# Causal attention: three PSUM banks for the maxima, one for the weighted sum, and the sum's transpose placed before the last maximum of a round

## The chip, the cores and the metric

The kernel runs on one core of a Trainium2 chip. Its engines each work through a queue of their own, in order: TensorE (PE in the profile; PEld is its loading of weights), VectorE (DVE), ScalarE (ACT), GpSimd (POOL) and SyncE (SP), which issues transfers. Engines wait for one another at semaphores. The metric is the device time of one execution in microseconds (us); the time of the kernel before is the median of three runs.

## The reference

The input is x of shape (8, 512, 128), with 16 heads of 8 features. Four layers follow one another: a Hopfield attention, a causal attention with a mixture of experts, a state-space layer with a feed-forward part, and the second layer once more. The change touches the causal attention alone, which therefore runs twice:

```python
scores = jnp.einsum('bhqd,bhkd->bhqk', q, k) / jnp.sqrt(jnp.float32(HD))
scores = jnp.where(causal, scores, -jnp.inf)
attn = jax.nn.softmax(scores, axis=-1)
y = jnp.einsum('bhqk,bhkd->bhqd', attn, v)
```

## The kernel before

`attention` (line 771 on) works on quads of four heads: 8 batches of 4 quads, 32 quads in a layer. For each quad the row maxima come first, since they are subtracted inside the matmul that makes the scores. TensorE writes queries against keys into a PSUM bank (`maximum`, L944, and for pairs of heads a matmul that adds the causal mask, L948), and VectorE reduces the bank to maxima. That is done twelve times in a quad, here called m0 to m11: m0 to m3 take two heads each (VectorE L1048; m0 and m1 are 128x256, m2 and m3 128x512), m4 to m7 one head with 384 keys, and m8 to m11 one head with 512 keys (VectorE L1052, a custom operation and a short read of its accumulator). Then TensorE turns the quad's maxima (`turn`, L956), VectorE casts them (`turned`, L1063), and SyncE shifts them into a row of the queries (`shift`). The twelve maxima and the turn are called a round here.

Later the scores are made in six units u0 to u5 (`scores`, L972), ScalarE takes exponentials (L922), GpSimd zeroes the future (L907), and TensorE multiplies by the values in four products, one for each block of 128 keys (`product`, L986), into a bank `o_ps`. VectorE transposes that bank to tokens (`to_tokens`, L1069), inverts the denominators (`invert`, L1073), divides (`divide`, L1078), and, once in four quads, transposes the batch's result (`to_features`, L1085).

PSUM has eight banks, all in use: four for scores (two tiles of two banks), two for the weighted sum (`o_ps`, by the quad's parity) and two for the maxima (`m_ps`, in turn: bank number `use(g, n) % 2`, where `use` counts 13 uses a quad, the turn being the 13th).

The order on each engine is written out by hand. TensorE, in quad i, runs the products of quad i, the scores of i and i+1, and the maxima of i+2. Its order in one quad is: turn of i+1, m0, scores u3, m1, product 0, m2, scores u4, m3, m4, product 1, m5, scores u5, m6, m7, product 2, m8, scores u0 of the next quad, m9, scores u1, m10, product 3, m11, scores u2. VectorE in the same time runs the cast, m0 to m3, the transpose to tokens of the quad before, m4, m5, the inversion, m6, the division, m7 to m9, in every fourth round the transpose to features, m10 and m11. TensorE may write a bank of maxima when VectorE has counted up `m_read` for its last use. A round ends with TensorE's turn, which needs m11, and the next begins with the cast of what the turn made.

At the start of a layer (the ramp), the rounds of the first two quads run with no scores or products beside them, and the third beside quad 0.

Of the kernel before, what the change touches and what calls it, by code (L numbers as in the profile page):

```python
# [22 lines left out]
P = 128  # L23
B, S, D = 8, 512, 128
NT = S // P
# [745 lines left out]
def attention(nc, name, v, q_stack, k_stack, wt, spread):  # L771
# [5 lines left out]
    with Scope(nc, name) as sc:  # L777
# [9 lines left out]
        ramp, masked_m = sc.sb("ramp", [P, S]), [sc.sb(f"masked_m{i}", [P, S], BF16) for i in range(2)]  # L787
        s_ps = [sc.ps(f"s{i}", [P, 2, S]) for i in range(2)]
        o_ps = [sc.ps(f"o{i}", [P, S]) for i in range(2)]
        m_ps = [sc.ps(f"m{i}", [P, S]) for i in range(2)]  # L790
# [15 lines left out]
        M_AHEAD = 2  # L806
# [14 lines left out]
        def use(i, n):  # L821

            return (TURN + 1) * i + n

# [10 lines left out]
        with nc.Block() as block:  # L835
# [92 lines left out]
            def _(pe):  # L928
# [4 lines left out]
                def maximum(b, g, n):  # L933

                    i, r, (heads, qt) = b * QUADS + g, g % RING, TOPS[n]
                    keys = (qt + 1) * P
                    if n == 0:
                        pe.wait_ge(ld[r], LOADS * 16 * (b + 1))
                    pe.wait_ge(m_read, M_AHEAD + use(i, n) - 2 + 1)
                    m = m_ps[use(g, n) % 2]  # L940
                    pair = len(heads) == 2
                    for k, j in enumerate(heads):
                        at, to = slice(TILE * (j % 2), TILE * (j % 2 + 1)), k * keys
                        mm = pe.matmul(m[:, to:to + keys], qs[r][at, j // 2, qt * P:(qt + 1) * P],  # L944
                                       ks[r][at, j // 2, 0:keys], start=(k == 0), stop=not pair, skip_group_check=True)
                    if pair:
                        diagonals = m[:, 0:2 * keys].rearrange("p (k c) -> p k c", c=keys)[:, :, qt * P:keys]
                        mm = pe.matmul(diagonals, identb[:, :], future[:, :].unsqueeze(1).to_broadcast([P, 2, P]),  # L948
                                       start=False, stop=True, skip_group_check=True)
                    mm.then_inc(m_done, 1)  # L950

                def turn(b, g):

                    i = b * QUADS + g
                    pe.wait_ge(m_read, M_AHEAD + use(i, TURN))
                    pe.transpose(m_ps[use(g, TURN) % 2][0:4 * NT, 0:P],  # L956
                                 top[g % 2][:, :, :, :].rearrange("p a j t -> p (a j t)"), ident).then_inc(m_done, 1)
# [18 lines left out]
                def product(b, g, kb):  # L976

                    i, lo = b * QUADS + g, kb * P
                    if kb == 0:
                        pe.wait_ge(NM.sem, NM.at(i - 2, "tok"))  # L980
                        pe.wait_ge(valued, i + 2)
                    pe.wait_ge(masked, NU * (AHEAD + i) + READY[kb])
                    for j in range(4):
                        u = [u for u in range(NU) if UNITS[u] in ((kb, j // 2), (kb, None))][0]
                        p = heads_of(pr_of(g, u), u)[:, j % 2, j // 2 if UNITS[u][1] is None else 0, :]
                        mm = pe.matmul(o_ps[g % 2][32 * j:32 * j + ONES, lo:S], vq[g % 2][:, kb, j, :], p,  # L986
# [41 lines left out]
            def _(dve):  # L1028
# [13 lines left out]
                def maximum(b, g, n):  # L1042
# [3 lines left out]
                    m = m_ps[use(g, n) % 2]  # L1046
# [3 lines left out]
                    else:  # L1050
                        dve.nop(nofuse=True)
                        dve.tensor_tensor_reduce(out=masked_m[n % 2][:, 0:keys], in0=m[:, 0:keys], in1=ramp[:, S - keys:S],  # L1052
# [4 lines left out]
                def turned(b, g):  # L1057
# [5 lines left out]
                    dve.tensor_copy(topt[g % 2][:, :], m_ps[use(g, TURN) % 2][0:4 * NT, 0:P]).then_inc(m_read, 1)  # L1063

                def to_tokens(b, g):
# [3 lines left out]
                    dve.transpose(tok[:, :, :].rearrange("p a m -> p (a m)"), o_ps[g % 2][:, :]).then_inc(*NM("tok"))  # L1069
# [17 lines left out]
                def quad(b, g, ahead):  # L1087

                    steps = {3: to_tokens, 5: invert, 6: divide}
                    if g + 1 == QUADS:  # L1090
                        steps[9] = to_features
                    if ahead or g + LEAD + 1 == QUADS:
                        turned(*later(b, g, LEAD))
                    for n in range(TURN):
                        if ahead:
                            maximum(*later(b, g, LEAD + 1), n)
                        if n in steps:
                            steps[n](b, g)

                dve.wait_ge(ready, 5)  # L1100
                for g in range(LEAD + 1):
                    if g:
                        turned(0, g - 1)
                    for n in range(TURN):
                        maximum(0, g, n)
                quads(dve, quad, LEAD + 1)
# [1442 lines left out]
```

## Time and profile before

| | |
|---|---|
| time before, median of 3 runs | 2931.57 us (2928.54 to 2933.2) |
| profiled execution, its own time | 2935.86 us |
| its span in the trace | 2934.1 us |
| PE / DVE / ACT / POOL busy in the span | 69% / 71% / 43% / 27% |
| the two causal attentions, from first to last instruction of the maxima | 902.5 us to 2697.2 us, with other layers between |

The profile is of one execution. Busy time is the union of an engine's instructions; "idle before" is the time that an engine stood still just ahead of an instruction, with the instruction that ended it. The granted clock is TensorE's, where 1.00 is 2.4 GHz and 0.50 is 1.2 GHz.

### The profile page before, as it was taken

What the parts mean: (1) busy time and instruction counts of PE and PEld (TensorE: products, weight loads), DVE (VectorE), ACT (ScalarE), POOL (GpSimd) and SP (SyncE); (2) the same over time, 40 slices, a digit from 0 to 9 for tenths busy, and PEclk for the clock granted to TensorE, in tenths of its full rate; (3) what the DMA queues carried; (4) which work ended last, traced back from release to release, by engine and by line L of the source; (5) the groups of instructions that cost most, each with busy time, mean ns of one, the idle gap of its engine ahead of it and who ended that gap; (6) DMA issues with size and microseconds to landing.
All of it is one profiled execution on the core that took longest, in us unless ns stands there. A gap on an engine that the chain in (4) does not pass through costs nothing. (4 is left out here: it accounts for less than half of the span.)

```text
span 2934.1 us, 44199 instructions
## 1 busy us (share of the span) xinstructions
PE 2016.4 (69%) x10762; PEld 685.1 (23%) x10762; DVE 2076.1 (71%) x4301; ACT 1270.3 (43%) x1555; POOL 802.7 (27%) x992
## 2 busy tenths in 40 slices
PE   4479999998666888861226767676676578887622
PEld 2221222221232222241211111111122222222421
DVE  6527777778576878757257889898945767886671
ACT  5758999995432545400014333333223325554000
POOL 2200000000131333310225666666611312333102
PEclk8689999999877999955657777777688779998555
DMA  4322112111142111120300000000001411111203
GB/s 149 91 72 65 56 56 59 53 43 32 43 115 55 46 42 45 35 90 0 105 0 0 1 0 0 0 0 0 0 0 38 125 48 44 47 42 33 86 0 104
DMA packets 131987, 133.56 MB, mean 46 GB/s; under 512 B 18240, under 2 KB 120768, under 8 KB 131648
## 3 DMA queue, kind: packets, MB, share of 16 engines
q1 hardware_dynamic: 130624, 129.95, 15.1%
q0 software_dynamic: 1280, 2.62, 0.3%
q8 instruction: 38, 0.62, 0.1%
q14 instruction: 45, 0.37, 0.0%
HBM read 68.80 MB, written 57.02 MB: 43 GB/s over the span
## 5 line engine op out<-in xcount | busy, mean ns | idle before, releaser
L584 ACT ACTIVATE h_pr<-h_s 128x1024 f32<-128x1024 f32 x512 | 498.0, 1022 | 112.1 <-PE h_s L623 100.9
L922 ACT ACTIVATE layer_attn_pr<-layer_attn_s 128x1024 f32<-128x1024 f32 (+2 forms) x384 | 327.5, 881 | 344.5 <-PE layer_attn_s L972 344.2
L677 DVE TENSOR_REDUCE h_top<-h_m 128x1 f32<-128x512 f32 x512 | 333.7, 681 | 103.4 <-PE h_m L600 102.5
L2310 POOL TENSOR_TENSOR all_v<-ss_st,ss_c_sb 128x512 f32<-128x512 f32 x256 | 345.3, 1351 | 214.3 <-DVE ss_st L2247 213.0
L907 POOL TENSOR_SCALAR_AFFINE_SELECT layer_attn_pr<-layer_attn_pr 128x256 f32<-128x256 f32 (+1 forms) x384 | 185.5, 483 | 502.7 <-ACT layer_attn_pr L922 502.5
L1052 DVE CUSTOM_DVE_ANT_0 layer_attn_masked_m<-layer_attn_m,layer_attn_ramp 128x384 bf16<-128x384 f32 (+1 forms) x512 | 303.6, 614 | 20.1 <-PE layer_attn_m L944 13.1
L944 PE MATMUL layer_attn_m<-layer_attn_ks,layer_attn_qs 64*128 64x128 bf16 (+3 forms) x1024 | 283.2, 321 | 49.3 <-DVE layer_attn_top L1052 37.0
L2247 DVE TENSOR_TENSOR_SCAN ss_st<-ss_decay,ss_u 128x512 f32<-128x512 f32 x256 | 310.2, 1212 | 0.0
L636 PE MATMUL h_o<-h_pr,h_vq 128*32 128x512 f32 x2048 | 273.6, 606 | 0.7 <-ACT h_pr L584 0.5
L2015 PE MATMUL ss_u<-ss_stack,ss_spread 96*128 96x512 bf16 x256 | 117.4, 471 | 177.9 <-DVE ss_st L2247 177.8
L623 PE MATMUL h_s<-h_qs,h_ks 64*128 64x512 bf16 x1024 | 221.9, 384 | 6.9 <-ACT h_pr L584 5.6
L1048 DVE TENSOR_REDUCE layer_attn_top<-layer_attn_m 128x2 f32<-128x256 f32 (+1 forms) x256 | 143.0, 560 | 103.5 <-PE layer_attn_m L948 98.2
L2239 DVE TENSOR_TENSOR ss_u<-ss_fb,ss_u 128x512 f32<-128x512 f32 x256 | 174.4, 684 | 58.5 <-PE ss_u L2015 57.2
L986 PE MATMUL layer_attn_o<-layer_attn_pr,layer_attn_vq 128*32 128x512 f32 (+3 forms) x2048 | 202.7, 469 | 4.3 <-POOL layer_attn_pr L907 4.0
L600 PE MATMUL h_m<-h_ks,h_qs 64*128 64x512 bf16 x512 | 189.7, 380 | 18.7 <-DVE h_top L677 18.3
L972 PE MATMUL layer_attn_s<-layer_attn_qs,layer_attn_ks 64*128 64x512 bf16 (+3 forms) x1024 | 179.0, 315 | 10.6 <-ACT layer_attn_pr L922 10.4
L565 POOL COPY h_vq<-all_v 128x128 f32<-128x128 f32 (+1 forms) x64 | 18.6, 293 | 538.2 <-PE h_o L636 538.1
L944 PEld LDWEIGHTS layer_attn_m<-layer_attn_ks,layer_attn_qs 64*128 64x128 bf16 x1024 | 86.0, 95 | 300.8 <-DVE layer_attn_top L1052 167.4
L623 PEld LDWEIGHTS h_s<-h_qs,h_ks 64*128 64x128 bf16 x1024 | 52.9, 93 | 257.6 <-ACT h_pr L584 224.0
L2025 PE MATMUL ss_y_ps<-all_v,space_wt_s 128*32 128x512 f32 x512 | 103.5, 894 | 5.7 <-POOL all_v L2310 4.8
L2146 ACT ACTIVATE ss_stack<-ss_m_ps 96x512 bf16<-96x512 f32 x64 | 37.8, 590 | 142.9 <-PE ss_m_ps L2006 142.9
L2015 PEld LDWEIGHTS ss_u<-ss_stack,ss_spread 96*128 96x128 bf16 x256 | 25.7, 102 | 312.8 <-DVE ss_st L2247 261.7
(347 smaller groups left out, 3080.6 us busy)
## 6 DMA issues: line engine op xcount, KB each, us to landing
layer_attn_qs<-stack_q SPq DMA_DIRECT2D x128, 98.0 KB
h_ks<-stack_k SPq DMA_DIRECT2D x128, 96.0 KB
stack_q<-layer_prep_q_part SPq DMA_DIRECT2D x96, 128.0 KB, 2.3
stack_k<-layer_prep_k_part SPq DMA_DIRECT2D x96, 128.0 KB, 2.3
layer_attn_ks<-stack_k SPq DMA_DIRECT2D x128, 96.0 KB
expert_planes<-layer_experts_in_zeros SPq DMA_DIRECT2D x16, 512.0 KB, 3.0
h_qs<-stack_q SPq DMA_DIRECT2D x64, 98.0 KB
stack_q<-hp_q_part SPq DMA_DIRECT2D x48, 128.0 KB, 2.3
```

The lines of the kernel that those rows point to most:

```text
L584: act.activation(pr[2 * (p % 2) + p2][:, :, :], s_ps[p2][:, :, :], ACT.Exp, scale=1.0)\
L600: pe.matmul(m_ps[(g + n) % 2][:, :], qs[SECOND][q[1]][at, j // 2, qt * P:(qt + 1) * P], ks[SECOND][q[1]][at, j // 2, :], start=True, stop= ...
L623: mm = pe.matmul(s_ps[p2][:, par, :], ks[k][g][at, p2, kb * P:(kb + 1) * P], qs[k][g][at, p2, :], start=True, stop=True)
L636: mm = pe.matmul(o_of(g, c, k)[32 * j:32 * j + ONES, :], vq[parity(g, c, k)][:, kb, j, :], pr[2 * (p % 2) + j // 2][:, j % 2, :], start=(k ...
L677: dve.tensor_reduce(top[g % 2][:, j % 2, j // 2, qt:qt + 1], m_ps[(g + n) % 2][:, :], AX.X, ALU.max, negate=True).then_inc(m_read, 1)
L907: pool.affine_select(out=diag, in_=diag, compare_op=ALU.is_ge, fill=0.0, base=0, pattern=pattern, channel_multiplier=-1).then_inc(masked, 1)
L922: act.activation(pr_of(g, u)[:, :, 0:w], s_ps[u % 2][:, :, 0:w], ACT.Exp, scale=SCALE)\
L944: mm = pe.matmul(m[:, to:to + keys], qs[r][at, j // 2, qt * P:(qt + 1) * P], ks[r][at, j // 2, 0:keys], start=(k == 0), stop=not pair, ski ...
L986: mm = pe.matmul(o_ps[g % 2][32 * j:32 * j + ONES, lo:S], vq[g % 2][:, kb, j, :], p, start=(kb == 0), stop=(kb == NT - 1), skip_group_chec ...
L1052: dve.tensor_tensor_reduce(out=masked_m[n % 2][:, 0:keys], in0=m[:, 0:keys], in1=ramp[:, S - keys:S], scale=-1.0, scalar=3e38, op0=ALU.add ...
L2247: dve.tensor_tensor_scan(out=st[j % STATES][:, :], data0=decay[f][:, :], data1=u_ps[BANK[j]][:, :], initial=0.0, op0=ALU.mult, op1=ALU.add ...
L2310: pool.tensor_tensor(hc[j % HC], st[j % STATES][:, :], c_sb[f][:, :], ALU.mult)\
```

## The change

The bank that the weighted sum gives up goes to the maxima. Step n of a round now uses bank `n % 3`, counted anew in each round, and the turn (n = 12) uses bank 0; `bank_read` gives the use that must have been read before. VectorE's transpose to tokens moves from behind m3 of the next round to between m10 and m11 of the same one; the inversion moves from behind m5 to behind m1, the division from behind m6 to behind m2, and the transpose to features from behind m9 to behind m4. The scratch tile `masked_m` has three buffers in place of two. The diff, cut to its core:

```diff
-        o_ps = [sc.ps(f"o{i}", [P, S]) for i in range(2)]
-        m_ps = [sc.ps(f"m{i}", [P, S]) for i in range(2)]
+        o_ps = sc.ps("o_ps", [P, S])
+        m_ps = [sc.ps(f"m{i}", [P, S]) for i in range(3)]
...
-        M_AHEAD = 2
+        M_AHEAD = 3
...
+        def bank_of(n):
+
+            return m_ps[n % 3]
+
+        def bank_read(i, n):
+
+
+            before = n - 3 if n >= 3 else max(k for k in range(TURN + 1) if k % 3 == n % 3) - (TURN + 1)
+            return M_AHEAD + use(i, before) + 1
...
-                    pe.wait_ge(m_read, M_AHEAD + use(i, n) - 2 + 1)
-                    m = m_ps[use(g, n) % 2]
+                    pe.wait_ge(m_read, bank_read(i, n))
+                    m = bank_of(n)
...
-                    pe.transpose(m_ps[use(g, TURN) % 2][0:4 * NT, 0:P],
+                    pe.transpose(bank_of(TURN)[0:4 * NT, 0:P],
...
-                        pe.wait_ge(NM.sem, NM.at(i - 2, "tok"))
+                        pe.wait_ge(NM.sem, NM.at(i - 1, "tok"))
...
-                    steps = {3: to_tokens, 5: invert, 6: divide}
+                    steps = {1: invert, 2: divide}
                     if g + 1 == QUADS:
-                        steps[9] = to_features
+                        steps[4] = to_features
...
                         if n in steps:
                             steps[n](b, g)
+                        if n == 10 and (ahead or g + 1 < QUADS):
+                            to_tokens(*later(b, g, 1))
```

What stands in a row on the engines shows where the change acts. On TensorE, at the start of a round in the loop of the second layer (m0 and m1 are PSUM banks of the maxima, qs and ks queries and keys, s scores), before:

```order
L956 MATMUL layer2_attn_m0<-all_wt,layer2_attn_top0 16x128 [waits layer2_attn_m_read]
L939 ISA [waits layer2_attn_loaded3]
L944 MATMUL layer2_attn_m1<-layer2_attn_ks3,layer2_attn_qs3 128x128 [waits layer2_attn_m_read]
L944 MATMUL layer2_attn_m1<-layer2_attn_ks3,layer2_attn_qs3 128x128
L948 MATMUL layer2_attn_m1<-layer2_attn_future,layer2_attn_identb 128x256
```

And in the changed kernel, at the same place:

```order
L966 MATMUL layer2_attn_m0<-all_wt,layer2_attn_top0 16x128 [waits layer2_attn_m_read]
L949 ISA [waits layer2_attn_loaded3]
L954 MATMUL layer2_attn_m0<-layer2_attn_ks3,layer2_attn_qs3 128x128 [waits layer2_attn_m_read]
L954 MATMUL layer2_attn_m0<-layer2_attn_ks3,layer2_attn_qs3 128x128
L958 MATMUL layer2_attn_m0<-layer2_attn_future,layer2_attn_identb 128x256
```

The order is the same, but the turn and the matmuls of step m0 behind it now write one bank, where before they wrote two.

On VectorE, at the start of a round (topt is the cast of the turned maxima, top the maxima, tok the tokens), before:

```order
L1063 CAST layer2_attn_topt0<-layer2_attn_m0 16x128 [waits layer2_attn_shift0]
L1045 ISA
L1048 TENSOR_REDUCE layer2_attn_top1<-layer2_attn_m1 128x2 [waits layer2_attn_m_done]
L1045 REGISTER_ALU
L1048 TENSOR_REDUCE layer2_attn_top1<-layer2_attn_m0 128x2 [waits layer2_attn_m_done]
L1045 REGISTER_ALU
L1048 TENSOR_REDUCE layer2_attn_top1<-layer2_attn_m1 128x2 [waits layer2_attn_m_done]
L1045 REGISTER_ALU
L1048 TENSOR_REDUCE layer2_attn_top1<-layer2_attn_m0 128x2 [waits layer2_attn_m_done]
L1067 ISA
L1068 REGISTER_ALU [waits layer2_attn_weighed]
L1069 STREAM_TRANSPOSE layer2_attn_tok<-layer2_attn_o0 128x512 [waits layer2_attn_norm]
```

And in the changed kernel:

```order
L1073 CAST layer2_attn_topt0<-layer2_attn_m0 16x128 [waits layer2_attn_shift0]
L1055 ISA
L1058 TENSOR_REDUCE layer2_attn_top1<-layer2_attn_m0 128x2 [waits layer2_attn_m_done]
L1055 REGISTER_ALU
L1058 TENSOR_REDUCE layer2_attn_top1<-layer2_attn_m1 128x2 [waits layer2_attn_m_done]
L1082 ISA
L1083 RECIPROCAL layer2_attn_rden<-layer2_attn_tok 128x16 [waits layer2_attn_norm]
L1055 REGISTER_ALU
L1058 TENSOR_REDUCE layer2_attn_top1<-layer2_attn_m2 128x2 [waits layer2_attn_m_done]
L1086 REGISTER_ALU
L1087 REGISTER_ALU [waits layer2_attn_norm]
L1088 TENSOR_TENSOR layer2_attn_tokn<-layer2_attn_tok,layer2_attn_rden 128x16x8 [waits layer2_attn_features]
```

The transpose to tokens has left this place, the inversion stands ahead of m2 and the division ahead of m3. At the end of the round the transpose stands before the last maximum in the changed kernel:

```order
L1062 ISA layer2_attn_masked_m1,layer2_attn_top1<-layer2_attn_m1,layer2_attn_ramp 128x512 [waits layer2_attn_m_done]
L1062 ISA layer2_attn_top1 128x1
L1077 ISA
L1078 REGISTER_ALU [waits layer2_attn_weighed]
L1079 STREAM_TRANSPOSE layer2_attn_tok<-layer2_attn_o_ps 128x512 [waits layer2_attn_norm]
L1055 REGISTER_ALU
L1062 ISA layer2_attn_masked_m2,layer2_attn_top1<-layer2_attn_m2,layer2_attn_ramp 128x512 [waits layer2_attn_m_done]
L1062 ISA layer2_attn_top1 128x1
```

It reads the one bank of the weighted sum there, behind the wait for the quad's last product, and m11 and the round's end stand behind it.

## Rows read from the trace of the kernel before

**Rows 1.** Windows: stretches at full and at half clock; columns as headed.

```profile
core 0: us, PE busy (x) PEld busy (x) DVE busy (x) ACT busy (x) POOL busy (x), PEclk, DMA share, GB/s
936.10:1057.90 121.80, 103.36 (x828) 33.51 (x828) 98.17 (x291) 62.06 (x73) 38.92 (x85) 1.00 0.15 44
1057.90:1072.45 14.55, 13.20 (x69) 3.41 (x69) 8.39 (x24) 4.98 (x6) 3.06 (x7) 0.54 0.14 46
```

**Rows 2.** Windows of the turn alone (L956), the first stretch of rows 1.

```profile
936.10:1057.90 121.80, 3.33 (x12) 1.05 (x12) 1.00 0.15 44
```

**Rows 3.** Timeline, VectorE, one round: start us, us, what, [idle before <-releaser].

```profile
977.19 0.28 DVE L1063 CAST layer_attn_topt<-layer_attn_m 16x128 bf16<-16x128 f32 x1 [0.48 <-PE layer_attn_m L956]
...
979.63 0.69 DVE L1048 TENSOR_REDUCE layer_attn_top<-layer_attn_m 128x2 f32<-128x512 f32 x1 [1.11 <-PE layer_attn_m L948]
980.39 0.69 DVE L1048 TENSOR_REDUCE layer_attn_top<-layer_attn_m 128x2 f32<-128x512 f32 x1
981.00 0.71 DVE L1069 STREAM_TRANSPOSE layer_attn_tok<-layer_attn_o 128x512 f32<-128x512 f32 x1
981.63 0.52 DVE L1052 CUSTOM_DVE_ANT_0 layer_attn_masked_m<-layer_attn_m,layer_attn_ramp 128x384 bf16<-128x384 f32 x1
...
982.08 0.56 DVE L1052 CUSTOM_DVE_ANT_0 layer_attn_masked_m<-layer_attn_m,layer_attn_ramp 128x384 bf16<-128x384 f32 x1
...
982.56 0.25 DVE L1073 RECIPROCAL layer_attn_rden<-layer_attn_tok 128x16 f32<-128x16 f32 x1
982.72 0.54 DVE L1052 CUSTOM_DVE_ANT_0 layer_attn_masked_m<-layer_attn_m,layer_attn_ramp 128x384 bf16<-128x384 f32 x1
...
983.18 0.29 DVE L1078 TENSOR_TENSOR layer_attn_tokn<-layer_attn_tok,layer_attn_rden 128x128 f32<-128x128 f32 x1
983.39 0.55 DVE L1052 CUSTOM_DVE_ANT_0 layer_attn_masked_m<-layer_attn_m,layer_attn_ramp 128x384 bf16<-128x384 f32 x1
...
984.07 0.69 DVE L1052 CUSTOM_DVE_ANT_0 layer_attn_masked_m<-layer_attn_m,layer_attn_ramp 128x512 bf16<-128x512 f32 x1
...
987.10 0.28 DVE L1063 CAST layer_attn_topt<-layer_attn_m 16x128 bf16<-16x128 f32 x1 [0.37 <-PE layer_attn_m L956]
```

**Rows 4.** Timeline, TensorE, the same round.

```profile
976.76 0.28 PE L956 MATMUL layer_attn_m<-all_wt,layer_attn_top 128*16 128x128 f32 x1 [1.21 <-DVE layer_attn_top L1052]
976.97 0.28 PE L944 MATMUL layer_attn_m<-layer_attn_ks,layer_attn_qs 64*128 64x128 bf16 x2
...
977.99 1.06 PE L986 MATMUL layer_attn_o<-layer_attn_pr,layer_attn_vq 128*32 128x512 f32 x8
978.99 0.39 PE L944 MATMUL layer_attn_m<-layer_attn_ks,layer_attn_qs 64*128 64x256 bf16 x2
...
980.07 0.28 PE L948 MATMUL layer_attn_m<-layer_attn_future,layer_attn_identb 128*128 128x256 bf16 x1
980.38 0.33 PE L944 MATMUL layer_attn_m<-layer_attn_ks,layer_attn_qs 64*128 64x384 bf16 x1
980.65 0.85 PE L986 MATMUL layer_attn_o<-layer_attn_pr,layer_attn_vq 128*32 128x384 f32 x8
981.43 0.33 PE L944 MATMUL layer_attn_m<-layer_attn_ks,layer_attn_qs 64*128 64x384 bf16 x1
...
983.53 0.39 PE L944 MATMUL layer_attn_m<-layer_attn_ks,layer_attn_qs 64*128 64x512 bf16 x1
...
985.14 0.43 PE L986 MATMUL layer_attn_o<-layer_attn_pr,layer_attn_vq 128*32 128x128 f32 x8
```

**Rows 5.** Timeline, VectorE, ramp of the second layer: rounds 0 and 1.

```profile
903.10 0.78 DVE L1048 TENSOR_REDUCE layer_attn_top<-layer_attn_m 128x2 f32<-128x256 f32 x2 [0.49 <-PE layer_attn_m L948]
...
911.21 0.28 DVE L1063 CAST layer_attn_topt<-layer_attn_m 16x128 bf16<-16x128 f32 x1 [0.47 <-PE layer_attn_m L956]
911.87 0.43 DVE L1048 TENSOR_REDUCE layer_attn_top<-layer_attn_m 128x2 f32<-128x256 f32 x1 [0.37 <-PE layer_attn_m L948]
...
922.12 0.28 DVE L1063 CAST layer_attn_topt<-layer_attn_m 16x128 bf16<-16x128 f32 x1 [1.63 <-PE layer_attn_m L956]
```

More of the change, by code:

```diff
@@ L786, in attention @@
         identb, future = sc.sb("identb", [P, P], BF16), sc.sb("future", [P, P], BF16)
-        ramp, masked_m = sc.sb("ramp", [P, S]), [sc.sb(f"masked_m{i}", [P, S], BF16) for i in range(2)]
+        ramp, masked_m = sc.sb("ramp", [P, S]), [sc.sb(f"masked_m{i}", [P, S], BF16) for i in range(3)]
         s_ps = [sc.ps(f"s{i}", [P, 2, S]) for i in range(2)]
-        o_ps = [sc.ps(f"o{i}", [P, S]) for i in range(2)]
-        m_ps = [sc.ps(f"m{i}", [P, S]) for i in range(2)]
+        o_ps = sc.ps("o_ps", [P, S])
+        m_ps = [sc.ps(f"m{i}", [P, S]) for i in range(3)]
         ld = [sc.sem(f"loaded{i}") for i in range(RING)]
@@ L985, in product @@
                         p = heads_of(pr_of(g, u), u)[:, j % 2, j // 2 if UNITS[u][1] is None else 0, :]
-                        mm = pe.matmul(o_ps[g % 2][32 * j:32 * j + ONES, lo:S], vq[g % 2][:, kb, j, :], p,
+                        mm = pe.matmul(o_ps[32 * j:32 * j + ONES, lo:S], vq[g % 2][:, kb, j, :], p,
                                        start=(kb == 0), stop=(kb == NT - 1), skip_group_check=True)
@@ L1045, in maximum @@
                     dve.wait_ge(m_done, M_AHEAD + use(i, n) + 1)
-                    m = m_ps[use(g, n) % 2]
+                    m = bank_of(n)
                     if len(heads) == 2:
@@ L1051, in maximum @@
                         dve.nop(nofuse=True)
-                        dve.tensor_tensor_reduce(out=masked_m[n % 2][:, 0:keys], in0=m[:, 0:keys], in1=ramp[:, S - keys:S],
+                        dve.tensor_tensor_reduce(out=masked_m[n % 3][:, 0:keys], in0=m[:, 0:keys], in1=ramp[:, S - keys:S],
                                                  scale=-1.0, scalar=3e38, op0=ALU.add, op1=ALU.min,
@@ L1062, in turned @@
                     dve.wait_ge(sh[g % 2], 32 * (AHEAD + 2 * b + g // 2))
-                    dve.tensor_copy(topt[g % 2][:, :], m_ps[use(g, TURN) % 2][0:4 * NT, 0:P]).then_inc(m_read, 1)
+                    dve.tensor_copy(topt[g % 2][:, :], bank_of(TURN)[0:4 * NT, 0:P]).then_inc(m_read, 1)
                 def to_tokens(b, g):
@@ L1068, in to_tokens @@
                     dve.wait_ge(NM.sem, NM.at(i, "tok") - 1)
-                    dve.transpose(tok[:, :, :].rearrange("p a m -> p (a m)"), o_ps[g % 2][:, :]).then_inc(*NM("tok"))
+                    dve.transpose(tok[:, :, :].rearrange("p a m -> p (a m)"), o_ps[:, :]).then_inc(*NM("tok"))
                 def invert(b, g):
@@ L1105, in _ @@
                         maximum(0, g, n)
+                        if g == LEAD and n == 10:
+                            to_tokens(0, 0)
                 quads(dve, quad, LEAD + 1)
```

## The prediction

> **What bounds the kernel now.** I read the windows first. In a stretch of the first causal attention at full clock neither engine is full: TensorE works 103.36 of 121.80 us, VectorE 98.17 [rows 1]. So two engines hand work to and fro, and the time is that of a loop through both. The turn's window shows 12 rounds in those 121.80 us [rows 2]. The timelines of one round give the loop. Round and m0 to m11 are used as in the section on the kernel; times are span times.
>
> Leg A, from VectorE's end of m11 to TensorE's m0: the cast's row says VectorE stood idle 0.48 before 977.19, so m11 ended at 976.71; TensorE turned at 976.76 and began m0 at 976.97: 0.26. Leg B, from there to VectorE's m2 at 979.63: 2.66, TensorE's queue alone (m0, scores u3, m1, product 0, m2). Leg C, VectorE from m2 to the end of m11 (987.10 - 0.37 = 986.73): 7.10, almost without a pause. Sum 10.02 [rows 3, 4]. Twelve such rounds are 120.24, which leaves 1.56 for the three rounds that also transpose to features: 0.52 each [rows 2].
>
> **What the change adds.** The turn and the next m0 now share a bank, one use after the other. TensorE stood 0.21 between the two (976.76 to 976.97), and now has to wait until VectorE has cast. The cast begins 0.48 after m11's end in one round and 0.37 in the next, and lasts 0.28; TensorE goes on 0.05 after VectorE releases it, as at the turn (976.71 to 976.76) [rows 3, 4]. So leg A becomes 0.81 or 0.70, on average 0.76: **+0.50**. Nothing hides it. TensorE is in order, and scores u3, m1, product 0 and m2 stand behind m0; VectorE waits for m2, as it does now for 1.11 us.
>
> Why not hope for more from the third bank at that wait of 1.11? The bank of m2 was read long before: m2's matmul starts at 978.99, straight behind product 0 (977.99, 1.06 long), and TensorE did not wait [rows 4]. The Trainium skill, "Perfetto Trace Analysis", section "Identifying Performance Opportunities", says that the same gap repeating on the engine that should be saturated can mean that there isn't enough PSUM for the next tile. Had it that cause here, the third bank would close it, and the sum would be lower by 1.11 a round; by the rows it is TensorE's queue, and the sum leaves it in.
>
> **What it takes away.** Leg C again, with the distances between starts that the rows show: a 512-column maximum 0.61 (980.39 to 981.00), the first 384-column one 0.45 (981.63 to 982.08), the next ones 0.48 (982.08 to 982.56), the inversion 0.16 (982.56 to 982.72), the division 0.21 (983.18 to 983.39), the transpose to tokens 0.63 (981.00 to 981.63) [rows 3].
> - The inversion moves into the idle stretch before m2: its 0.16 leaves the leg.
> - The division stands before m3, which today waits for TensorE: from m2 to m3 0.76 pass where 0.61 would do. With it 0.82.
> - The transpose keeps its 0.63. Product 3 has to be done. It ran at 985.14 for 0.43; with two steps less ahead of it TensorE comes to it earlier, and VectorE to the transpose at 985.09 in the walk below. A wait here would need product 3 to slip by about half a microsecond.
> - m8 to m11 today follow at up to 0.68; with a bank more they can follow at 0.61.
>
> The walk, keeping m2 at 979.63: division 980.24, m3 980.45, m4 981.06, free at 981.51. But m5's matmul stands behind product 1 (980.65, 0.78 until m5) in TensorE's queue, and the third bank frees only m4 ahead of it, which waits from the mask matmul of 980.07 to 980.38. I take m4 0.09 earlier (bounds 0 and 0.31) and so m5's matmul at 981.34. It is readable 0.15 after its end, as in m8 (983.53 + 0.39 to 984.07): 981.34 + 0.33 + 0.15 = 981.82 [rows 3, 4]. VectorE therefore **waits 0.31 before m5**, a wait that the transpose and the inversion cover today. From there m6 982.30, m7 982.78, m8 983.26, m9 983.87, m10 984.48, transpose 985.09, m11 985.72, its end 0.70 later at 986.42. Leg C is 6.79: **-0.31**. For m8 not to wait, TensorE must reach it 1.38 after m5 (983.26 - 0.54 - 981.34); scores u5, m6 and m7 at 0.27 each (as m4 to product 1) and product 2 at two thirds of product 1's 0.78 come to 1.33. That is tight.
>
> A round thus costs 0.50 - 0.31 = **+0.19**, bounded by 0.50 - 0.62 = -0.12 (no wait before m5) and by 0.50 - 0.16 = +0.34 (the inversion's slot alone is won).
>
> In the rounds with the transpose to features (0.52 today) that transpose now stands behind m4, where 0.31 of its 0.63 fall into the wait: 0.32, so 0.20 less, and these rounds come out at -0.01, no change. Rounds at half clock (14.55 instead of 10.02, TensorE busy 13.20 of it [rows 1]) get the longer leg A too, but their waits for VectorE's banks in leg C go: I take 0, bounds -0.3 and +0.5 for four of them.
>
> **The ramp.** The first two rounds of a layer have no products between the maxima, so there the third bank does help. Round 0 runs from 903.10 to 910.74 (911.21 - 0.47), 7.64; at the distances above, with 0.36 for a first pair and one wait for TensorE, it is 6.5: -1.1. Round 1 runs from 911.87 to 920.49 (922.12 - 1.63), 8.62, at half clock; I estimate 7.4: -1.2 [rows 5]. The new wait at one turn costs 0.44. So -1.9 a layer, -3.8 for two (bounds 0 and -5). The end of a layer I cost at nothing: product 0 of the last quads waits for the single bank's transpose, but also for exponentials that come later.
>
> **The sum.** A layer has 32 rounds, two in the ramp. Of the two layers' 60 others I count 14 with features, 4 at half clock, 2 third rounds still at half clock, and 40 like the one walked through: 40 x 0.19 = +7.6, ramp -3.8, rest 0: **+3.8**. The profiled execution took 2935.86 (span 2934.1) and lies 4.3 above the median, so its sum is 2939.7 and the median's 2931.57 + 3.8 = 2935.4. I forecast **2935**, that is no change: 0.2%, or 5.9 us, is about what a measurement of this kernel can tell from none.
>
> **The rivals.**
> 1. *Faster.* TensorE reaches m5 in time and VectorE runs leg C without a pause: -0.12 a round, 40 x -0.12 - 3.8 = -8.6: 2923. For it: product 1's rows overlap, and m4 may go more than 0.09 earlier. Against: product 1 alone takes 0.78, and m5 would have to come 0.31 earlier than walked. Chance 0.22.
> 2. *Slower.* The wait at the turn comes in full and TensorE misses the 1.38 between m5 and m8, so that VectorE waits there once more. It decides from 0.05 beyond my 1.33 on; each 0.1 past that is 4 us. With 0.15 only the inversion's slot is left: +0.34 a round, 13.6 - 3.8 = +9.8, and with the ramp winning nothing +13.6: 2941 to 2945, I say 2943. For it: the margin is thin, and scores u5 and product 2 wait for ScalarE and GpSimd. Chance 0.25.
> 3. *The clock.* TensorE now pauses at each turn for half a microsecond more. A stretch at half clock costs 14.55 - 10.02 = 4.5 us [rows 1], and four lie in the long run of rounds; three more would give 2935 + 13.5 = 2948, two fewer 2926. The Trainium skill, "TensorE: Matmul & The Clock Gate", section "A second HAM failure mode: psum-queue depth-cycling", tells of a kernel whose small pauses between groups of matmuls in changing banks made the clock swing; here TensorE pauses in every round already, 1.21 us before the turn, with the granted clock at 1.00 for 121.80 us [rows 1, 4]. Chance 0.08.
> 4. *The gap before m2 closes*, as the rule on repeated gaps would have it: 40 x (0.19 - 1.11) - 3.8 = -40.6: 2891. The rows speak against it. Chance 0.02.
>
> **How the numbers follow.** My own case has 0.43, with 2929 to 2941 as its range, some four fifths of it within 0.2%. Faster: 0.22 + 0.02 and a little of the clock's and of my own case, 0.26. Slower: 0.25, most of the clock's, and a tenth of a whole from my own case and from its upper end: 0.36. Same: 0.38. The range reaches over both large rivals: 2921 to 2948.
>
> **What would show it.** In the changed trace the turn's matmul and m0's lie about 0.76 apart less 0.05, that is 0.7, where 0.21 stood, and m0 is released by the cast. VectorE idles 0.3 before m5, released by TensorE's L954, and not before m8 to m11. The transpose to tokens has no idle time ahead of it. Ordinary rounds last 10.2, those with features 10.5, and the first two rounds of a layer end about 2 us earlier. The prediction is wrong if m0 does not wait for the cast, if m5 is ready when VectorE comes to it, or if the stretches at half clock change in number.

## The result and the profile after: 3.9% slower, and most of it in TensorE's clock

The changed kernel takes 3045.92 us (median of 4 runs, 3045.1 to 3053.59) against 2932.39 us before on the same chip: a ratio of 1.0392, 95% interval 1.0374 to 1.041. I had forecast 2935, in a range of 2921 to 2948. The profiled execution took 3045.1 us, with a span of 3043.4. Ratios are of fast executions: two stood far out and are left out of them, one of the kernel before at 3262.08 us and one of tok_last_fill, below, at 4560.9.

The loss lies in the two causal attentions. From the first turn of a layer to its last the turn's rows give 328.5 and 328.4 us before, 383.2 and 386.4 after: 112.7 us more in sum. The two profiled executions differ by 109.2 us, so the rest of the kernel took a little less, and all of the loss is here.

The page's groups of instructions hold the first hint. Of the kernel before (line, engine, what, count | busy us, mean ns | idle before, releaser):

```profile
L944 PE MATMUL layer_attn_m<-layer_attn_ks,layer_attn_qs 64*128 64x128 bf16 (+3 forms) x1024 | 283.2, 321 | 49.3 <-DVE layer_attn_top L1052 37.0
L1048 DVE TENSOR_REDUCE layer_attn_top<-layer_attn_m 128x2 f32<-128x256 f32 (+1 forms) x256 | 143.0, 560 | 103.5 <-PE layer_attn_m L948 98.2
L986 PE MATMUL layer_attn_o<-layer_attn_pr,layer_attn_vq 128*32 128x512 f32 (+3 forms) x2048 | 202.7, 469 | 4.3 <-POOL layer_attn_pr L907 4.0
```

And of the changed kernel, the same three (L954, L1058, L996):

```profile
L954 PE MATMUL layer_attn_m<-layer_attn_ks,layer_attn_qs 64*128 64x128 bf16 (+3 forms) x1024 | 291.6, 363 | 31.1 <-DVE layer_attn_topt L1073 26.9
L1058 DVE TENSOR_REDUCE layer_attn_top<-layer_attn_m 128x2 f32<-128x256 f32 (+1 forms) x256 | 142.7, 559 | 194.1 <-PE layer_attn_m L958 193.8
L996 PE MATMUL layer_attn_o_ps<-layer_attn_pr,layer_attn_vq 128*32 128x512 f32 (+3 forms) x2048 | 257.1, 582 | 3.7 <-POOL layer_attn_pr L917 3.7
```

The same matmuls, in the same number, last longer: 363 ns for 321, 582 for 469. VectorE's reductions keep their length (559 for 560) and wait twice as long for TensorE. This points at the engine's clock rather than at an order or a bank, and the windows show it. Of the kernel before, the whole of the first causal attention's loop:

```profile
core 0: us, PE busy (x) PEld busy (x) DVE busy (x) ACT busy (x) POOL busy (x), PEclk, DMA share, GB/s
936.10:1239.30 303.20, 258.71 (x2001) 82.10 (x2001) 237.64 (x703) 149.44 (x175) 93.65 (x203) 0.95 0.15 43
```

Of the changed kernel, the same, and behind it six stretches that follow one another (compare [rows 1]):

```profile
936.10:1292.90 356.80, 293.12 (x1984) 90.12 (x1982) 232.44 (x699) 146.36 (x173) 90.98 (x202) 0.76 0.12 36
...
941.66:955.32 13.66, 10.16 (x91) 3.52 (x87) 11.14 (x36) 7.72 (x9) 4.73 (x12) 1.00 0.11 32
955.32:965.56 10.24, 9.38 (x51) 2.66 (x51) 4.50 (x14) 2.43 (x3) 1.38 (x4) 0.50 0.14 40
965.56:979.21 13.65, 10.36 (x95) 3.52 (x87) 11.45 (x36) 7.58 (x9) 4.84 (x11) 1.00 0.16 50
979.21:986.04 6.83, 5.57 (x26) 1.56 (x26) 2.73 (x9) 1.05 (x3) 0.82 (x2) 0.50 0.20 56
986.04:992.86 6.82, 4.92 (x45) 1.69 (x44) 5.94 (x20) 4.17 (x5) 2.75 (x6) 1.00 0.01 3
992.86:1003.10 10.24, 9.94 (x54) 2.76 (x56) 4.83 (x15) 2.43 (x3) 1.91 (x4) 0.50 0.14 39
```

The clock in these windows is at one of two levels, 1.00 and 0.50, so a mean of 0.76 is 48% of the time at half clock ((1 - 0.76) / 0.5), where the mean of 0.95 before is 10%. Behind the ramp each layer's loop shows 19 stretches at half clock, where two stood before. The timeline of TensorE says what it did when the clock fell. Changed kernel, one round:

```profile
943.65 0.34 PE L982 MATMUL layer_attn_s<-layer_attn_qs,layer_attn_ks 64*128 64x384 bf16 x2
945.57 0.28 PE L966 MATMUL layer_attn_m<-all_wt,layer_attn_top 128*16 128x128 f32 x1 [1.58 <-DVE layer_attn_top L1062]
946.22 0.28 PE L954 MATMUL layer_attn_m<-layer_attn_ks,layer_attn_qs 64*128 64x128 bf16 x2 [0.37 <-DVE layer_attn_topt L1073]
...
953.54 0.34 PE L982 MATMUL layer_attn_s<-layer_attn_qs,layer_attn_ks 64*128 64x384 bf16 x2
955.69 0.38 PE L966 MATMUL layer_attn_m<-all_wt,layer_attn_top 128*16 128x128 f32 x1 [1.81 <-DVE layer_attn_top L1062]
956.56 0.28 PE L954 MATMUL layer_attn_m<-layer_attn_ks,layer_attn_qs 64*128 64x128 bf16 x1 [0.49 <-DVE layer_attn_topt L1073]
```

TensorE has run ahead and done scores u2; then it waits for VectorE's m11 (1.58 us), turns, and waits again for the cast (0.37). In the second such pause, at 955.32, the clock falls, and the turn that follows lasts 0.38 us, not 0.28. Before, an ordinary pause was 0.74 us and the next matmul followed the turn at once:

```profile
946.16 0.28 PE L956 MATMUL layer_attn_m<-all_wt,layer_attn_top 128*16 128x128 f32 x1 [0.74 <-DVE layer_attn_top L1052]
946.37 0.28 PE L944 MATMUL layer_attn_m<-layer_attn_ks,layer_attn_qs 64*128 64x128 bf16 x2
```

The 1.21 of [rows 4] belongs to a round with a transpose to features. And that longer pause is where the clock of the kernel before fell. Of its four stretches at half clock three begin inside such a pause of 1.21 us and the fourth 1.85 us behind the turn of one of 1.28; the two loops have 14 such pauses, and no stretch begins at one of 0.74. One of the four, with the turn in it:

```profile
1047.42:1057.64 10.22, 8.55 (x69) 2.75 (x69) 8.28 (x24) 5.55 (x7) 3.25 (x7) 1.00 0.13 39
1057.64:1071.29 13.65, 12.77 (x68) 3.41 (x69) 7.79 (x23) 4.10 (x6) 2.79 (x6) 0.50 0.15 49
```

```profile
1057.93 0.38 PE L956 MATMUL layer_attn_m<-all_wt,layer_attn_top 128*16 128x128 f32 x1 [1.21 <-DVE layer_attn_top L1052]
```

Over all rounds the turn's waits for VectorE grow from 46.4 us (55 times) to 95.6 us (62 times). In the second attention most of the pause of every fourth round lies ahead of scores u2, which wait for ScalarE, and these sums leave that part out.

At full clock the loop is close to the one I walked. VectorE, the round of the same stretch (compare [rows 3]):

```profile
944.85 0.65 DVE L1062 CUSTOM_DVE_ANT_0 layer_attn_masked_m<-layer_attn_m,layer_attn_ramp 128x512 bf16<-128x512 f32 x1
...
945.88 0.28 DVE L1073 CAST layer_attn_topt<-layer_attn_m 16x128 bf16<-16x128 f32 x1 [0.37 <-PE layer_attn_m L966]
...
948.88 0.69 DVE L1058 TENSOR_REDUCE layer_attn_top<-layer_attn_m 128x2 f32<-128x512 f32 x1 [0.95 <-PE layer_attn_m L958]
...
951.06 0.56 DVE L1062 CUSTOM_DVE_ANT_0 layer_attn_masked_m<-layer_attn_m,layer_attn_ramp 128x384 bf16<-128x384 f32 x1 [0.22 <-PE layer_attn_m L954]
...
954.33 0.71 DVE L1079 STREAM_TRANSPOSE layer_attn_tok<-layer_attn_o_ps 128x512 f32<-128x512 f32 x1
...
954.97 0.65 DVE L1062 CUSTOM_DVE_ANT_0 layer_attn_masked_m<-layer_attn_m,layer_attn_ramp 128x512 bf16<-128x512 f32 x1
```

From turn to turn this round took 10.12 us (945.57 to 955.69), with a wait of 0.22 before m5 (951.06) and none before m8 to m11 or the transpose. The ramp, compare [rows 5]:

```profile
903.12 2.18 DVE L1058 TENSOR_REDUCE layer_attn_top<-layer_attn_m 128x2 f32<-128x256 f32 x4 [0.53 <-PE layer_attn_m L958]
...
910.12 0.28 DVE L1073 CAST layer_attn_topt<-layer_attn_m 16x128 bf16<-16x128 f32 x1 [0.47 <-PE layer_attn_m L966]
...
920.01 0.28 DVE L1073 CAST layer_attn_topt<-layer_attn_m 16x128 bf16<-16x128 f32 x1 [1.30 <-PE layer_attn_m L966]
```

### The profile page after: what moved, and what is told of

Its sections match the earlier page's. It is cut to its first block and busy times, and to the rows that moved or that the text cites. A ratio compares the mean times of both kernels' runs of the same rounds, so it can differ in the third digit from the quotient of the medians.

```text
span 3043.4 us, 44199 instructions
## 1 busy us (share of the span) xinstructions
PE 2086.0 (69%) x10762; PEld 700.4 (23%) x10762; DVE 2064.7 (68%) x4301; ACT 1267.2 (42%) x1555; POOL 798.8 (26%) x992
## 5 line engine op out<-in xcount | busy, mean ns | idle before, releaser
L1062 DVE CUSTOM_DVE_ANT_0 layer_attn_masked_m<-layer_attn_m,layer_attn_ramp 128x384 bf16<-128x384 f32 (+1 forms) x512 | 292.5, 615 | 47.5 <-PE layer_attn_m L954 46.8
L954 PE MATMUL layer_attn_m<-layer_attn_ks,layer_attn_qs 64*128 64x128 bf16 (+3 forms) x1024 | 291.6, 363 | 31.1 <-DVE layer_attn_topt L1073 26.9
L1058 DVE TENSOR_REDUCE layer_attn_top<-layer_attn_m 128x2 f32<-128x256 f32 (+1 forms) x256 | 142.7, 559 | 194.1 <-PE layer_attn_m L958 193.8
L996 PE MATMUL layer_attn_o_ps<-layer_attn_pr,layer_attn_vq 128*32 128x512 f32 (+3 forms) x2048 | 257.1, 582 | 3.7 <-POOL layer_attn_pr L917 3.7
L954 PEld LDWEIGHTS layer_attn_m<-layer_attn_ks,layer_attn_qs 64*128 64x128 bf16 x1024 | 94.6, 106 | 289.9 <-DVE layer_attn_top L1062 110.1
```

The costliest lines, as they stand in the source:

```text
L996: mm = pe.matmul(o_ps[32 * j:32 * j + ONES, lo:S], vq[g % 2][:, kb, j, :], p, start=(kb == 0), stop=(kb == NT - 1), skip_group_check=True)
L1062: dve.tensor_tensor_reduce(out=masked_m[n % 3][:, 0:keys], in0=m[:, 0:keys], in1=ramp[:, S - keys:S], scale=-1.0, scalar=3e38, op0=ALU.add ...
```

## Experiments

The theory: TensorE's pause around the turn is what the clock answers to; the change made the pause longer, and so the clock falls at two turns in three. The rivals: the wait of m0 for the cast does it; TensorE has too little work in a round, wherever it stands; or the loop itself is slower than I walked. A "filler" below is a 512-column bf16 matmul of constants into a bank that is free and written anew afterwards, so the output stays whole. PEclk is the mean granted clock over the loop of the first causal attention, from 936.10 us to its last turn.

| run | time, us | ratio to before (95%) | PEclk | pause ahead of the turn at full clock, us |
|---|---|---|---|---|
| kernel before | 2932.39 | 1 | 0.95 | 0.74, with features 1.21 |
| changed kernel | 3045.92 | 1.0392 (1.0374, 1.041) | 0.76 | 1.58 to 1.83 |
| fill | 2923.37 | 0.9968 (0.9957, 0.9979) | 1.00 | 0.60, then fillers |
| turn_b1 | 3107.46 | 1.0597 (1.058, 1.0615) | 0.63 | 1.58 |
| late_tok | 3034.28 | 1.0358 (1.0333, 1.0383) | 0.80 | 1.28 |
| turn_wait | 2998.96 | 1.0235 (1.0188, 1.0282) | 0.91 | 0.74, with features 1.21; then 0.37 to 0.49 |
| fill_else | 3083.85 | 1.0506 (1.0488, 1.0525) | 0.86 | 1.61 to 1.83 |
| before_fill | 2916.55 | 0.9938 (0.9921, 0.9954) | 1.00 | 0.07, with features 0.60, beside fillers |
| fill_b1 | 2890.43 | 0.9853 (0.9837, 0.9869) | 1.00 | 0.60, then fillers |
| tok_last | 2915.38 | 0.9933 (0.9916, 0.9949) | 0.88 | 1.20 |
| tok_last_fill | 2856.74 | 0.9738 (0.9726, 0.9751) | 1.00 | filled |
| fill_2 | 2937.91 | 1.0018 (1.0009, 1.0027) | 1.00, second layer 0.94 | 0.59, fillers, 0.61 |

**fill**: the changed kernel with five fillers ahead of each turn.

```diff
                 def turn(b, g):
...
+                    pe.wait_ge(m_read, M_AHEAD + use(i, 10) + 1)
+                    for _ in range(5):
+                        pe.matmul(bank_of(10)[:, :].rearrange("p (k c) -> p k c", c=P), identb[:, :],
+                                  future[:, :].unsqueeze(1).to_broadcast([P, 4, P]), start=True, stop=True, skip_group_check=True)
                     pe.wait_ge(m_read, M_AHEAD + use(i, TURN))
```

> The changed kernel with five extra bf16 matmuls of 512 columns before each turn, written into the bank that m10 has left (their result is overwritten by m1); all waits and the order stay. Theory A (the clock: TensorE's pause between scores u2 and m0, 2.2 to 2.7 us in the changed kernel, makes the granted clock fall to half; the loop itself costs 10.2 us a round): half-clock stretches in the two attentions drop from some 24 a layer to a few, ordinary rounds 10.2 us, time 2930 to 2950 us. Theory B (the loop itself is longer than walked, the clock only follows from less work per round): the fillers change nothing or cost time, 3040 us or more.

More work made the kernel 122 us faster than the changed one. TensorE of this kernel, around a turn (L967 is the filler, L970 the turn):

```profile
992.60 0.34 PE L986 MATMUL layer_attn_s<-layer_attn_qs,layer_attn_ks 64*128 64x384 bf16 x2
993.54 1.25 PE L967 MATMUL layer_attn_m<-layer_attn_future,layer_attn_identb 128*128 128x512 bf16 x5 [0.60 <-DVE layer_attn_top L1066]
994.75 0.28 PE L970 MATMUL layer_attn_m<-all_wt,layer_attn_top 128*16 128x128 f32 x1
995.52 0.28 PE L954 MATMUL layer_attn_m<-layer_attn_ks,layer_attn_qs 64*128 64x128 bf16 x2 [0.49 <-DVE layer_attn_topt L1077]
```

The windows of the loop:

```profile
936.10:1230.90 294.80, 265.02 (x2134) 94.14 (x2130) 229.27 (x699) 146.38 (x173) 90.82 (x203) 1.00 0.15 45
```

No fall behind the ramp, in either attention, although 0.60 us of the pause stays ahead of the fillers. So the loss is the clock's, and the loop could be read at last: 10.24 and 10.12 us for ordinary rounds, 10.42 for those with features. The fillers have a price too: in the second attention every fourth round, whose pause lies ahead of scores u2, takes 10.73.

**turn_b1**: the changed kernel with the turn in m1's bank, so that m0 doesn't wait for the cast.

```diff
-            return m_ps[n % 3]
+            return m_ps[1 if n == TURN else n % 3]
...
-            before = n - 3 if n >= 3 else max(k for k in range(TURN + 1) if k % 3 == n % 3) - (TURN + 1)
+            before = n - 3 if n >= 3 else (TURN - 2, TURN, TURN - 1)[n] - (TURN + 1)
```

> The changed kernel with the turn in bank 1 instead of bank 0, so that m0 need not wait for the cast (m1 does, behind scores u3). Theory A: the pause shortens from 2.2 to about 1.8 us before m0 but stays twice that of before (0.95); ordinary rounds at full clock take 9.7 us; the number of half-clock stretches decides: with as many as in the changed kernel about 3015 us, with few of them about 2910 us. Theory C (the wait for the cast alone is what costs): below 2935 us with the clock at full in nearly all rounds.

It is the slowest of all, beyond both times that I had expected. The turn and one stretch of its round:

```profile
1009.78 0.38 PE L966 MATMUL layer_attn_m<-all_wt,layer_attn_top 128*16 128x128 f32 x1 [1.58 <-DVE layer_attn_top L1062]
```

```profile
1009.62:1019.86 10.24, 10.08 (x53) 2.79 (x55) 4.98 (x17) 2.43 (x3) 2.16 (x5) 0.50 0.14 39
```

Nearly every round lasts 13.65 us, 10.24 of them at half clock from just ahead of the turn on. The wait for the cast is gone and the clock falls more, not less: that rival is out, and the pause ahead of the turn is enough. How far the clock falls does not follow that pause's length alone, though: it is 1.58 here and up to 1.83 in the changed kernel, which loses less.

**late_tok**: the kernel before (two banks each) with only VectorE's order changed.

```diff
-                    steps = {3: to_tokens, 5: invert, 6: divide}
+                    steps = {1: invert, 2: divide}
...
-                        steps[9] = to_features
+                        steps[4] = to_features
...
+                        if n == 10 and (ahead or g + 1 < QUADS):
+                            to_tokens(*later(b, g, 1))
...
```

> The kernel before with its two banks each, and only VectorE's order changed as in the change (transpose to tokens between m10 and m11, inversion behind m1, division behind m2, features behind m4). The pause before the turn grows by the transpose, 0.74 to 1.37 us, and m0 follows the turn at once. Theory A: rounds 9.9 us at full clock; if 1.6 us of pause in all is enough to let the clock fall, 2970 to 3030 us, else 2925. Theory C: 2925 us.

By itself the order costs 100 us (2934.2 to 3034.28), most of what the change loses. Two of TensorE's maxima and its turn, and two of VectorE's maxima, in a round at full clock:

```profile
988.76 0.33 PE L944 MATMUL layer_attn_m<-layer_attn_ks,layer_attn_qs 64*128 64x384 bf16 x1 [0.55 <-DVE layer_attn_top L1052]
...
990.88 0.39 PE L944 MATMUL layer_attn_m<-layer_attn_ks,layer_attn_qs 64*128 64x512 bf16 x1 [0.42 <-DVE layer_attn_top L1052]
...
993.39 0.28 PE L956 MATMUL layer_attn_m<-all_wt,layer_attn_top 128*16 128x128 f32 x1 [1.28 <-DVE layer_attn_top L1052]
```

```profile
988.14 0.56 DVE L1052 CUSTOM_DVE_ANT_0 layer_attn_masked_m<-layer_attn_m,layer_attn_ramp 128x384 bf16<-128x384 f32 x1 [0.32 <-PE layer_attn_m L944]
...
990.13 0.69 DVE L1052 CUSTOM_DVE_ANT_0 layer_attn_masked_m<-layer_attn_m,layer_attn_ramp 128x512 bf16<-128x512 f32 x1 [0.32 <-PE layer_attn_m L944]
```

The transpose between m10 and m11 lengthens TensorE's pause from 0.74 to 1.28. The loop at full clock is 10.41 us, longer than I had expected: with two banks VectorE waits before m5 and again before m8, and no transpose stands there to hide it. TensorE waits 0.55 and 0.42 for those banks. The changed kernel has the same order and three banks: in its round of 945.57 these two waits are gone, and 1.81 us stand ahead of the next turn in place of 1.28.

**turn_wait**: the kernel before with only the shared bank: its two banks of maxima are counted anew in each round, so that the turn and m0 use one.

```diff
-                    pe.wait_ge(m_read, M_AHEAD + use(i, n) - 2 + 1)
-                    m = m_ps[use(g, n) % 2]
+                    pe.wait_ge(m_read, M_AHEAD + use(i, n) - (2 if n else 1) + 1)
+                    m = m_ps[n % 2]
...
```

> The kernel before with the bank number counted anew in each round, so that the turn and m0 share bank 0 and m0 waits for the cast; nothing else moves. The price of leg A alone: +0.50 us a round, 0.5 x 58 = 29 us: 2960 us if the clock stays at full. TensorE's busy share per round falls below that of the changed kernel at full clock, so if a low share alone let the clock fall, it would fall here as well: above 3000 us. Theory A with the pause split by the turn (0.74 before it, 0.4 behind): 2960 to 2975 us.

```profile
954.29 0.28 PE L956 MATMUL layer_attn_m<-all_wt,layer_attn_top 128*16 128x128 f32 x1 [0.74 <-DVE layer_attn_top L1052]
955.05 0.28 PE L944 MATMUL layer_attn_m<-layer_attn_ks,layer_attn_qs 64*128 64x128 bf16 x2 [0.48 <-DVE layer_attn_topt L1063]
```

By itself the shared bank costs 65 us (2934.2 to 2998.96); with the 100 of late_tok that is more than the changed kernel loses, so the two don't simply add. Full-clock rounds grow from 10.03 to 10.58 and 10.47: leg A's 0.50, measured by itself. And 24 of 62 rounds now touch half clock, the ramp's included, where 11 did. Of the 17 stretches behind the ramp ten begin behind a pause of 1.21 or 1.28 us and seven behind one of 0.74 or 0.81, where none began before: a pause of 0.74 that is followed by another 0.48, with the turn between, is worse than 0.74 alone. The time lies between the two cases of the expectation, so this run doesn't decide whether a round's whole work or its pauses count.

**fill_else**: the changed kernel with the same five fillers put ahead of m2, where TensorE is at work anyway.

```diff
                     m = bank_of(n)
+                    if n == 2:
+                        for _ in range(5):
+                            pe.matmul(m[:, :].rearrange("p (k c) -> p k c", c=P), identb[:, :],
+                                      future[:, :].unsqueeze(1).to_broadcast([P, 4, P]), start=True, stop=True, skip_group_check=True)
```

> The change, with five idle-value matmuls of 512 columns a round put ahead of maximum 2 (on the path from m0 to the third maximum), where TensorE is at work anyway; their result is overwritten, so the output is whole. The pause at the turn stays as the change has it (1.6 to 1.8 us ahead of the turn). The theory that the pause at the turn is what the clock answers to: the clock still falls at nearly every turn, the round is longer by five matmuls at full or at half clock, and the time is 3110 to 3180 us. The rival, that TensorE has simply too little work in a round and any five matmuls would do: the clock holds as in the run that filled the pause, and the time is that run's 2923 plus 62 rounds by 5 x 0.216 = 1.08 us, some 2990 us.

```profile
936.10:1309.60 373.50, 308.47 (x2145) 99.91 (x2144) 230.28 (x702) 147.19 (x174) 91.12 (x203) 0.86 0.12 35
```

The same work in another place doesn't hold the clock: 24 stretches at half clock in the first layer's loop. But they are shorter, 3.4 or 6.8 us where the changed kernel's are 6.8 to 10.2, and the time lies below the range I gave. What TensorE does in the rest of the round counts for something too (0.86 for 0.76); the place at the turn counts for more (1.00).

**before_fill**: the kernel before with two fillers ahead of its turn, behind the reading of m10.

```diff
+                    pe.wait_ge(m_read, M_AHEAD + use(i, 10) + 1)
+                    for _ in range(2):
+                        pe.matmul(m_ps[use(g, 10) % 2][:, :].rearrange("p (k c) -> p k c", c=P), identb[:, :],
+                                  future[:, :].unsqueeze(1).to_broadcast([P, 4, P]), start=True, stop=True, skip_group_check=True)
```

> The kernel before, with two idle-value matmuls of 512 columns between maximum 10's being read and the turn, in the 0.74 us in which TensorE waits for maximum 11; no wait is added that ends later. If the pause at the turn is what the clock answers to, the four stretches at half clock that the kernel before shows in its rounds go, at 3 to 4.5 us each: 2916 us (2912 to 2922). If those four came from something else, the time stays at 2932 to 2934 us.

```profile
936.10:1228.70 292.60, 264.91 (x2050) 83.31 (x2042) 236.00 (x701) 148.67 (x174) 93.30 (x202) 1.00 0.15 45
```

All four stretches went, and part of those in the ramp. The kernel before had lost 17 us to the same cause.

**fill_b1** (fill and turn_b1 together), **tok_last** (turn_b1, with the transpose behind m11), **tok_last_fill** (tok_last with five fillers in the bank of m9) and **fill_2** (fill with two fillers). The edit of tok_last beside that of turn_b1, and the filler's place in tok_last_fill:

```diff
-                        if n == 10 and (ahead or g + 1 < QUADS):
+                        if n == 11 and (ahead or g + 1 < QUADS):
...
+                    pe.wait_ge(m_read, M_AHEAD + use(i, 9) + 1)
+                    for _ in range(5):
+                        pe.matmul(bank_of(9)[:, :].rearrange("p (k c) -> p k c", c=P), identb[:, :],
+                                  future[:, :].unsqueeze(1).to_broadcast([P, 4, P]), start=True, stop=True, skip_group_check=True)
...
```

> The change with the pause filled by five idle-value matmuls and the turn in the bank of maximum 1, so that m0 need not wait for the cast. If my prediction's leg A is right (the shared bank costs 0.50 us a round) and a filled pause holds the clock, a round is 9.7 us and the time 2923 - 62 x 0.5 = 2892 us, faster than both kernels. If the shorter round only moves the wait elsewhere (m1 behind the cast, or exponentials that ScalarE still owes), 2910 to 2923 us. If the clock falls all the same, as in the run that had the turn in that bank without filler, over 3050 us.

Ordinary rounds last 9.68 us, 0.5 less than in fill, and the time came out within 2 us of that theory's: the shared bank is worth what leg A said, once the clock is held.

> The change with the turn in the bank of maximum 1 and the quad's sum turned to tokens behind the last maximum, not ahead of it: VectorE reads maximum 11 as early as in the kernel before, so TensorE waits some 0.75 to 0.95 us ahead of the turn, not 1.6 to 1.8. The theory of the pause: the clock holds in nearly every round as in the kernel before, a round is 9.2 to 9.7 us, and the time 2880 to 2910 us. If the clock falls by what three banks let TensorE do anywhere (it runs ahead and then stands), whatever the length of this one pause, 3000 to 3100 us as in the run with the turn in that bank.

The pause didn't go back to 0.75. TensorE still runs ahead, and stands at full clock in this one place alone (with features another 0.18):

```profile
979.98 0.28 PE L966 MATMUL layer_attn_m<-all_wt,layer_attn_top 128*16 128x128 f32 x1 [1.20 <-DVE layer_attn_top L1062]
```

```profile
936.10:1225.70 289.60, 254.21 (x1949) 84.56 (x1947) 223.28 (x690) 144.75 (x171) 89.34 (x200) 0.88 0.15 44
```

Some 3 rounds in 4 hold a stretch at half clock and last 10.5 to 10.8 us, the others 9.07 to 9.38. My expectation missed; the time lies between its two cases, as the pause does.

> The kernel with the turn in the bank of maximum 1 and the sum turned to tokens behind the last maximum, with five idle-value matmuls of 512 columns ahead of each turn, in the bank of maximum 9 once that is read (two maxima ahead of the last, so that they end before the turn may start). Without them the clock fell in three of four rounds: 10.51 us for such a round, 9.07 to 9.38 us for one at full clock. If a filled pause holds the clock here too, 47 rounds get back 1.2 us each: 2915 - 56 = some 2860 us, the fastest of all. If the fillers get in the way of the maxima, or ScalarE's exponentials become the bound, 2880 to 2900 us. If the clock falls all the same, 2915 us or more.

```profile
936.10:1195.80 259.70, 258.22 (x2100) 93.17 (x2096) 223.32 (x692) 144.76 (x171) 89.64 (x200) 1.00 0.17 49
```

The fastest version: 2856.74 us, 2.6% below the kernel before, and some 60 below before_fill, where the pause is filled too. Of the change, the third bank and the new order are worth having, with the turn in another bank than m0, the transpose behind m11, and the pause filled.

> The change with two idle-value matmuls ahead of each turn where an earlier run had five. TensorE's pause ahead of the turn is then about 1.2 to 1.4 us, not 1.6 to 1.8 (no filler) or nothing (five). If the length of the pause decides, a part of the rounds falls to half clock and the time lies between that of five fillers and that of none: 2940 to 3020 us. If only a wholly filled pause helps, 3046 us; if any work in the pause is enough, 2923 us.

```profile
983.04 0.61 PE L967 MATMUL layer_attn_m<-layer_attn_future,layer_attn_identb 128*128 128x512 bf16 x2 [0.59 <-DVE layer_attn_top L1066]
984.26 0.28 PE L970 MATMUL layer_attn_m<-all_wt,layer_attn_top 128*16 128x128 f32 x1 [0.61 <-DVE layer_attn_top L1066]
984.91 0.28 PE L954 MATMUL layer_attn_m<-layer_attn_ks,layer_attn_qs 64*128 64x128 bf16 x2 [0.37 <-DVE layer_attn_topt L1077]
```

```profile
2380.00:2690.80 310.80, 263.08 (x2058) 87.97 (x2058) 231.31 (x703) 156.17 (x181) 91.03 (x203) 0.94 0.14 42
```

The last row is the second layer's loop. Two fillers leave 0.59 us ahead of them and 0.61 behind, and behind the ramp the first layer held full clock throughout while the second lost four stretches: just below the range I gave, and near the edge. Beside tok_last this bears on the rival of too little work. TensorE stands still for 1.57 us of this round of some 10.2, in three pieces, and keeps its clock; in tok_last it stands still for 1.20 of 9.08, in one piece, and loses it in three rounds of four. So between these two it is not the idle time of a round in sum that decides, but how it is cut up.

## Why the prediction was wrong

- **Leg A, +0.50: right.** m0 waits for the cast, 0.37 to 0.49 us behind the turn; from m11's end to m0 that is 0.71 or 0.82, as worked out (0.70 or 0.81). turn_wait shows it alone.
- **Leg B unchanged: right.** Of the changed kernel, 946.22 (m0) to 948.88 (m2) is 2.66.
- **Leg C, -0.31 with a new wait before m5: right, and a little small.** The wait is 0.22 for 0.31, and nothing waits behind it. Rivals 1 and 2 both fell.
- **Rounds: right at full clock**, as fill shows them. Ordinary ones 10.24 and 10.12 for 10.21 forecast, with features 10.42 for 10.5. The gap before m2 stayed (0.95): rival 4 fell.
- **The ramp, -1.9 a layer: right.** From a layer's first reduction to its second turn's cast it is 2.1 us shorter in both layers; in the first that cast is at 920.01 for 922.12.
- **The rounds at half clock, taken to stay at four and costed at 0: wrong, and with them the whole sum.** They are 19 stretches in each layer's loop. The rival that had the clock in it was priced at three more stretches, 2948, with a chance of 0.08. The price of one stretch, 4.5 us, was nearer than their number: fill, without the 38 of both layers, is 122.6 us faster than the changed kernel, 3.2 each.

That step failed in two places. First, I argued against it with a row that doesn't carry it: "TensorE pauses in every round already, 1.21 us before the turn". That row was of a round with a transpose to features. Most rounds paused 0.74 or less, 14 of 60 some 1.21, and all four stretches began in or just behind one of those 14; the full-clock stretch of [rows 1] that I leaned on ends in one. The same trace, read by the pause, spoke for the rival. Second, I sized the new pause by the wait for the cast alone, half a microsecond. But VectorE's transpose now lies between m10 and m11 and adds 0.54 ahead of the turn (late_tok: 1.28 for 0.74). The third bank takes away TensorE's waits at the maxima, so that it finishes m11 and scores u2 sooner; from late_tok to the changed kernel the pause grows by another 0.30 to 0.55. That makes the 1.58 to 1.83 of the trace, and with the cast 2.2 to 2.7 from scores u2 to m0, where 0.95 stood. Here the engine that got further ahead of the other waited for it in one piece.

The Trainium skill, "TensorE: Matmul & The Clock Gate", section "A second HAM failure mode: psum-queue depth-cycling", which I cited and held to bear little on this loop, tells of such a case: short idle times between groups of matmuls that make the clock swing. The changed kernel's trace agrees (granted clock 0.76 in the loop). The Trainium skill, "Perfetto Trace Analysis", section "Matmul Optimizations", says that the engine scales its power with utilization and that matmuls should run back to back in batches; fill agrees, at 1.00 with five matmuls more a round.

Had the clock held in both kernels, the change would cost some 2923.37 - 2916.55 = 6.8 us. This is an estimate from fill and before_fill, which ran on two chips and hold unlike numbers of fillers; my sum for the loop and the ramp was 3.8.

The runs show that filling the pause removes the falls and the loss, and that the same work elsewhere doesn't. Not settled is what about the pause decides, and why turn_b1, whose pause is a little shorter than that of the changed kernel, loses more. Its rounds have all come to one length, 13.65 us, and the clock falls at one place in each; nothing was run that changes only that.

## What to carry to other kernels

Before costing an edit of a loop on two engines, look up TensorE's longest pause in a round, in every kind of round, and ask what the edit does to it, beside what it does to the loop's length: here 0.2 us of loop was forecast well, and a pause grown by a microsecond came with 1.8 us a round. See too at which pause the clock falls today. Where mean matmul durations rise with the same count, look at the granted clock before any wait. If the pause can't be removed, matmuls of no use in it can pay for themselves.

## What the runs showed of the hardware

- Matmuls whose result is thrown away made a kernel faster: two per turn took 17 us off the kernel before, five took 122 us off the changed one and 59 off tok_last.
- Pauses far shorter than a round were enough: with some 1.2 us ahead of each turn 3 of 4 rounds lost clock (tok_last); before, the four falls came in or behind four of the 14 pauses of 1.21 or 1.28, and none at one of 0.74.
- 1.57 us of idle time in three pieces, none over 0.61, kept full clock through the first loop (fill_2), where 1.20 in one piece did not (tok_last).
- Without fillers ahead of the turn every fall behind the ramp came between the start of the pause and 2.5 us behind the turn. Half clock then lasted 3.4 us at the least and 20.5 at the most (late_tok), also through work in which TensorE was busy 9.38 of 10.24 us (changed kernel).
